# Attention of four heads at once: P times V in four column tiles, and softmax sums by pair sums on Pool

### What does this kernel compute?

```
x   = x + tanh(g_xattn) * attention(layernorm(x), ctx, ctx)   # B 16, S 512, D 512, 16 heads of 32
        scores = (Q K^T) / sqrt(32); attn = softmax(scores)   # Q, K, V projected, with biases
        out = (attn V, heads side by side) @ w_o.T + b_o
x   = x + tanh(g_ffn) * moe(layernorm(x))                     # 8 experts, 2 for each token, SwiGLU, hidden 1024
```

### What does the change do?

P times V is made for a group of four heads: for each key block, four matmuls with the 32 columns of V alone, each in a column tile of its own, all in one bank of PSUM. They go into two bursts of eight matmuls for a group. Pool adds p_exp of key blocks 0 and 1, and of 2 and 3 (presum, 128x512 elements, eight for a group). A third burst of eight matmuls multiplies these pair sums by ones, and leaves the sums in turn_ps, a bank shared with the transpose of the maxima. ScalarE copies O and the sums once for a group each. O needs no DMA to be stacked, the sums one for a group. The copies of V into v_ones go. The slots of the output projection and of what follows it move back by three, the reciprocal by three (to slot 0 of the second head of a group), the multiplication by the reciprocals by three.

```
-        v_in = sb("v_in", [P, KB, HALF * HD])
-        v_ones = [sb(f"v_ones_{i}", [P, KB, HALF, 2 * HD]) for i in range(2)]
+        v_half = [sb(f"v_half_{i}", [P, KB, HALF * HD]) for i in range(2)]
         m_cols = sb("m_cols", [P, 2, GH * KB])
         m_rows = sb("m_rows", [GH * KB, 2, P], F32R)
-        p_exp = sb("p_exp", [P, 2, 2, KB, S])
-        staged = sb("staged", [P, 2, S])
-        o_pack = sb("o_pack", [P, 2, S])
+        p_exp = sb("p_exp", [P, GH, KB, S])
+        p_sum = sb("p_sum", [P, GH + 1, 2, S])
+        staged_o = sb("staged_o", [P, 2, S])
+        staged_s = sb("staged_s", [P, S])
...
-        PROJECT_AT = [divmod(27 + 4 * t + g, KB) for t in range(TT) for g in range(NG)]
-        RESIDUAL_AT = [divmod(31 + 4 * t, KB) for t in range(TT)]
-        MOMENTS_AT, *NORM_AT = [divmod(44 + n, KB) for n in range(3)]
-        TURN_AT = [divmod(48 + k, KB) for k in range(KT)]
-        X2T_AT = [divmod(48 + k, KB) for k in range(KT)]
-        LOGITS_AT = divmod(53, KB)
-        TAKE_LOGITS_AT, TURN_LOGITS_AT, SCORES_AT, EXP_AT, MASK_AT = [divmod(55 + n, KB) for n in range(5)]
+        PROJECT_AT = [divmod(30 + 4 * t + g, KB) for t in range(TT) for g in range(NG)]
+        RESIDUAL_AT = [divmod(34 + 4 * t, KB) for t in range(TT)]
+        MOMENTS_AT, *NORM_AT = [divmod(47 + n, KB) for n in range(3)]
+        TURN_AT = [divmod(51 + k, KB) for k in range(KT)]
+        X2T_AT = [divmod(51 + k, KB) for k in range(KT)]
+        LOGITS_AT = divmod(56, KB)
+        TAKE_LOGITS_AT, TURN_LOGITS_AT, SCORES_AT, EXP_AT, MASK_AT = [divmod(58 + n, KB) for n in range(5)]
...
-                def stack_pair():
-                    i = (h - 5) % H // 2
-                    n = (h - 5) // GH
-                    part, w = n % 2, i % 2
-                    if w == 0:
-                        at_least(sp, o_norm_ready, NG * b + n - 1)
-                        sp.sem_inc(group_begun, 1)
-                    sp.wait_ge(o_staged, pairs_before(b, h - 5) + 1)
-                    for t in range(2):
-                        sp.dma_start(o_pack[HD * (2 * w + t):HD * (2 * w + t) + HD, part, :],
-                                     staged[2 * HD * t:2 * HD * t + HD, w, :]).then_inc(o_stacked[w], 16)
-                    sp.dma_start(sums[2 * TT * w:2 * TT * w + 2 * TT, part, :], staged[HD:P:2 * HD, w, :]).then_inc(sums_stacked[w], 16)
+                def stack_sums():
+                    n = h // GH - 2
+                    part = n % 2
+                    sp.wait_ge(sums_staged, NG * b + n + 1)
+                    sp.sem_inc(v_begun, 1)
+                    at_least(sp, recip_done, NG * b + n - 1)
+                    sp.dma_start(sums[:, part, :], staged_s[0:P:HD, :]).then_inc(sums_stacked[part], 16)
...
-                if h % 2 == 1 and head_exists(b, h - 5):
-                    stack_pair()
+                if h % GH == 0 and group_exists(b, h // GH - 2):
+                    stack_sums()
...
-                if h % GH == 0 and group_exists(b, h // GH - 2):
+                if h % GH == 1 and group_exists(b, h // GH - 2):
                     spread_recip()
...
-                if h in (1, 6) and not tail:
-                    i = h // 6
-                    pool.wait_ge(v_loaded, 16 * (2 * b + i + 1))
-                    at_least(pool, pair_done, PAIRS * b - PAIRS // 2 * (1 - i))
-                    pool.sem_inc(v_begun, 1)
-                    pool.tensor_copy(v_ones[i][:, :, :, 0:HD], v_in[:].rearrange("p k (h c) -> p k h c", c=HD)).then_inc(v_ready[i], 1)
                 for kb in range(KB):
+                    if kb == 0 and head_exists(b, h - 3):
+                        presum(b, h - 3, 1)
+                    if kb == 2 and head_exists(b, h - 2):
+                        presum(b, h - 2, 0)
                     if group_exists(b, n):
-                        if h % GH == 1 and kb == 3:
+                        if h % GH == 2 and kb == 2:
                             part = n % 2
-                            group_stacked(pool, o_stacked, 32, G)
+                            pool.wait_ge(o_staged, G + 1)
                             pool.wait_ge(recip_spread[part], 16 * groups_of_parity(b, n))
                             at_least(pool, ot_lo_ready, G)
-                            pool.tensor_tensor(o_t[:], o_pack[:, part, :], recip_rows[:, part, :], ALU.mult).then_inc(o_norm_ready, 1)
-                        if h % GH == 3 and kb == 0:
-                            g = (h // GH - 2) % NG
+                            pool.tensor_tensor(o_t[:], staged_o[:, part, :], recip_rows[:, part, :], ALU.mult).then_inc(o_norm_ready, 1)
+                        if h % GH == 3 and kb == 3:
+                            g = n % NG
...
+            def presum(b, h0, a):
+                n, j = divmod(h0, GH)
+                pool.wait_ge(exp_done, KB * (H * b + h0) + 2 * a + 2)
+                at_least(pool, summed, NG * b + n - (1 if j == 0 else 0))
+                pool.sem_inc(group_begun, 1)
+                pool.tensor_tensor(p_sum[:, sum_slot(n, j), a, :], p_exp[:, j, 2 * a, :], p_exp[:, j, 2 * a + 1, :], ALU.add).then_inc(presummed, 1)
...
-                        if kb == 0 and h % 2 == 0:
-                            at_least(act, pair_done, pairs_before(b, h - 2) - 1)
-                        act.activation(p_exp[:, (h - 2) // 2 % 2, h % 2, kb, :], st_ps[:, kb % 2, :], ACT.Exp,
-                                       scale=SCALE).then_inc(exp_done, 1)
-                    if kb == 0 and h % 2 == 1 and head_exists(b, h - 5):
-                        i = (h - 5) % H // 2
-                        act.wait_ge(pair_done, pairs_before(b, h - 5) + 1)
-                        at_least(act, o_stacked[i % 2], 32 * (NG * b + (h - 5) // GH))
-                        at_least(act, sums_stacked[i % 2], 16 * (NG * b + (h - 5) // GH))
-                        act.activation(staged[:, i % 2, :], pv_ps[:], ACT.Copy).then_inc(o_staged, 1)
+                        n, j = divmod(h - 2, GH)
+                        G = NG * b + n
+                        if j == 0:
+                            at_least(act, pv_done, KB * (G - 1) + kb + 1)
+                        if kb % 2 == 0:
+                            at_least(act, presummed, 2 * GH * (G - 1) + 2 * j + kb // 2 + 1)
+                        act.activation(p_exp[:, j, kb, :], st_ps[:, kb % 2, :], ACT.Exp, scale=SCALE).then_inc(exp_done, 1)
+                    if kb == 3 and h % GH == 2 and group_exists(b, h // GH - 1):
+                        n = h // GH - 1
+                        act.wait_ge(pv_done, KB * (NG * b + n + 1))
+                        at_least(act, o_norm_ready, NG * b + n - 1)
+                        act.activation(staged_o[:, n % 2, :], pv_ps[:], ACT.Copy).then_inc(o_staged, 1)
+                    if kb == 3 and h % GH == 3 and group_exists(b, h // GH - 1):
+                        n = h // GH - 1
+                        act.wait_ge(summed, NG * b + n + 1)
+                        at_least(act, sums_stacked[(n - 1) % 2], 16 * groups_of_parity(b, n - 1))
+                        act.activation(staged_s[:], turn_ps[:], ACT.Copy).then_inc(sums_staged, 1)
...
-                    if h % GH == 0 and kb == 1 and group_exists(b, h // GH - 2):
+                    if h % GH == 1 and kb == 0 and group_exists(b, h // GH - 2):
                         n = h // GH - 2
                         part = n % 2
-                        group_stacked(dve, sums_stacked, 16, NG * b + n)
+                        dve.wait_ge(sums_stacked[part], 16 * groups_of_parity(b, n))
                         at_least(dve, recip_spread[part], 16 * groups_of_parity(b, n) - 16)
                         dve.reciprocal(recip[:, part, :], sums[:, part, :]).then_inc(recip_done, 1)
...
+                        at_least(pe, sums_staged, NG * b + n - 1)
                         pe.transpose(turn_ps[0:GH * KB, 0:P], m_cols[:, n % 2, :], ident).then_inc(m_turned, 1)
-                    if kb == 3 and h % 2 == 1 and head_exists(b, h - 3):
-                        pair_values(b, h, h - 3, 0)
-                    if kb == 3 and h % 2 == 0 and head_exists(b, h - 4):
-                        pair_values(b, h, h - 4, 2)
+                    if kb == 3 and h % GH == 1 and group_exists(b, h // GH - 1):
+                        group_values(b, h // GH - 1, 0)
+                    if kb == 1 and h % GH == 2 and group_exists(b, h // GH - 1):
+                        group_values(b, h // GH - 1, 2)
+                    if kb == 1 and h % GH == 3 and group_exists(b, h // GH - 1):
+                        group_sums(b, h // GH - 1)
...
-            def pair_values(b, h, h0, kb0):
-                i = h0 % H // 2
-                half, hv = divmod(2 * i, HALF)
-                par = h0 // 2 % 2
+            def group_values(b, n, kb0):
+                G = NG * b + n
+                half, first_head = divmod(GH * (n % NG), HALF)
                 if kb0 == 0:
-                    at_least(pe, o_staged, pairs_before(b, h0))
```

(68 more changed lines are left out.)

### What does the profiler show before the change?

The page is one execution under the profiler, slowest core; times in us unless marked ns, Lnnn a source line. Parts: engine busy times, 40 slices in busy tenths (PEclk is TensorE's granted clock), DMA queues, the critical chain, the costliest instruction groups (busy, mean ns, idle before and its releaser), DMA issues.

```text
span 4606.3 us, 73277 instructions
## 1 busy us (share of the span) xinstructions
PE 4392.1 (95%) x25418; PEld 3405.8 (74%) x25419; DVE 2010.6 (44%) x3935; ACT 1527.2 (33%) x2992; POOL 696.3 (15%) x542
## 2 busy tenths in 40 slices
PE   8999979999999999994999999999999999999999
PEld 7878834444444444442899999999999999999998
DVE  5555446666666666662323223233232232423322
ACT  2222224544444444441323223232232232323222
POOL 0000011222222222222102011102020020200100
PEclk9999979999999999996999999999999999999999
DMA  6666654544454455533212111213122131211111
GB/s 214 197 202 209 199 153 130 152 148 151 149 150 148 139 152 151 151 112 129 91 37 87 27 36 32 82 32 91 27 78 46 27 89 34 87 30 39 27 29 31
DMA packets 266601, 471.39 MB, mean 102 GB/s; under 512 B 47175, under 2 KB 67015, under 8 KB 266568
## 3 DMA queue, kind: packets, MB, share of 16 engines
q1 hardware_dynamic: 223528, 349.86, 25.9%
q0 software_dynamic: 43040, 121.13, 10.1%
HBM read 276.23 MB, written 176.82 MB: 98 GB/s over the span
## 4 chain that ended last, share of the span: by engine, by line
PE 52%; DMA 0%; DVE 0%; issue 0%; SPq 0%; ACT 0%; POOL 0%; ACTq 0%; POOLq 0%; DVEq 0%
PE up_ps L1365 11%; PE up_ps L1367 11%; PE up_ps L1366 11%; PE down_ps L1379 6%; PE down_ps L1381 6%; PE down_ps L1380 6%; PE turn_m_ps L1349 1%; DMA rows<-pad 0%; DMA xg<-rows 0%; DMA ident_m<-in_ident_dram 0%; POOL out_dram L1205 0%; DVE up_lo L1307 0%; ACT L1247 0%; ACT up_hi L1247 0%; SPq L1168 0%
## 5 line engine op out<-in xcount | busy, mean ns | idle before, releaser
L1365 PE MATMUL up_ps<-xt_hi,up_hi 128*128 128x256 f32 x4416 | 1237.4, 280 | 5.5 <-DVE up_lo L1307 5.5
L1367 PE MATMUL up_ps<-xt_lo,up_hi 128*128 128x256 f32 x4416 | 1233.0, 279 | 0.0
L1366 PE MATMUL up_ps<-xt_hi,up_lo 128*128 128x256 f32 x4416 | 1232.7, 279 | 0.0
L795 DVE TENSOR_REDUCE m_cols<-smax_ps 128x1 f32<-128x512 f32 x1024 | 671.9, 682 | 498.5 <-PE smax_ps L946 496.2
L1365 PEld LDWEIGHTS up_ps<-xt_hi,up_hi 128*128 128x128 f32 x4416 | 829.5, 188 | 9.1 <-issue 5.9
L1367 PEld LDWEIGHTS up_ps<-xt_lo,up_hi 128*128 128x128 f32 x4416 | 830.9, 188 | 0.0
L1366 PEld LDWEIGHTS up_ps<-xt_hi,up_lo 128*128 128x128 f32 x4416 | 826.7, 187 | 3.2
L722 ACT ACTIVATE p_exp<-st_ps 128x512 f32<-128x512 f32 x1024 | 593.0, 598 | 705.3 <-PE st_ps L954 694.4
L1326 DVE TENSOR_TENSOR h_raw<-gated_half,up_ps 128x256 f32<-128x256 f32 x552 | 232.2, 421 | 1119.3 <-ACT gated_half L1266 1119.2
L946 PE MATMUL smax_ps<-kst,qst 96*128 96x512 f32 x1024 | 477.8, 467 | 79.0 <-DVE m_cols L795 67.5
L1266 ACT ACTIVATE gated_half<-up_ps 128x256 f32<-128x256 f32 x552 | 211.5, 383 | 946.0 <-PE up_ps L1367 944.9
(11 more groups left out here) (176 smaller groups left out, 5095.3 us busy)
## 6 DMA issues: line engine op xcount, KB each, us to landing
xg<-rows SPq DMA_DIRECT2D x70, 512.0 KB, 4.0
qst<-q_parts SPq DMA_DIRECT2D x128, 256.0 KB, 3.9
kst<-k_parts SPq DMA_DIRECT2D x128, 256.0 KB, 3.8
up_raw<-in_w_dram POOLq DMA_DIRECT2D x32, 1024.0 KB, 7.0
ctx_raw<-in_ctx_t_dram SPq DMA_DIRECT2D x16, 1024.0 KB, 6.8
x_tok<-in_x_dram SPq DMA_DIRECT2D x16, 1024.0 KB, 9.3
k_parts<-kst_hi SPq DMA_DIRECT2D x64, 256.0 KB, 6.2
k_parts<-kst_lo SPq DMA_DIRECT2D x64, 256.0 KB, 5.8
```

The source lines that it names most:

```text
L795: dve.tensor_reduce(m_cols[:, n % 2, KB * j + kb:KB * j + kb + 1], smax_ps[:, kb % 2, :], AX_X, ALU.max).then_inc(max_done, 1)
L1365: pe.matmul(out, up_hi[:, w, k, cols], xt_hi[:, k, :], start=(k == 0), stop=False)
L1366: pe.matmul(out, up_lo[:, w, k, cols], xt_hi[:, k, :], start=False, stop=False)
L1367: last = pe.matmul(out, up_hi[:, w, k, cols], xt_lo[:, k, :], start=False, stop=(k == KT - 1))
```

### What were the times without the change?

| | |
|---|---|
| time, median of 3 runs | 4616.23 us (4614.95 to 4619.06) |
| the profiled execution's own time | 4608.01 us |
| its span | 4606.3 us |
| PE busy over the span | 4392.1 us (95%) |
| DVE, ACT, POOL busy over the span | 2010.6, 1527.2, 696.3 us |
| 1200 to 1400 us, inside the attention: PE busy | 187.48 of 200.00 us |
| the same stretch: DVE, ACT, POOL busy | 126.16, 95.85, 49.98 us |

### What was predicted before the run?

TensorE was taken to set the attention's pace, shared with VectorE where no projection lies between the slots. About 110 us of gain less 20 of stall left near 90: 4526 us, range 4480 to 4585.

### What happened to the run time?

Change in run time: +1.2%.

The kernel after takes 4681.61 us (median; 4637.74 to 4683.18), the kernel before on the same chips 4614.95 us. The ratio is 1.0123, 95% interval 1.0101 to 1.0145: slower, by 47 to 67 us. Two of the seven runs of after took 4637.74 and 4647.59 us, the other five 4680 to 4683; why stays open. In the profiled executions nearly all of the loss lies in the attention: the last product with keys as rows ends at 2102.2 us of the span before and at 2175.6 us after, and what follows takes 2504.2 and 2506.0 us.

The account below looks back on a forecast made before the run.

Parts of the forecast that it names:

- What a burst costs: In the attention, a burst of two quads should take 1.86 to 2.26 us, three 5.6 to 6.8, against 7.44 now.
- What was to be given back: In the attention: about 20 us of stall from the later sums; Pool at about 17 us a group, nearly full.
- A stall at the reciprocal: VectorE's reciprocal, five slots behind the copy of the sums: half a us in many groups, about 20 us.
- the feared case: Pool's additions stretch to 1.6 us, Pool sets a group at about 20.6 us against 18.8, near 4730 us; slower 0.09.
- each burst that goes saves about its length: In an attention head without projection, a burst takes 1.86 us of 4.70, saved whether TensorE or VectorE is followed.

### Why was the prediction wrong?

The forecast was 4526 us, a gain of about 90; the kernel became slower, 4681.61 us against 4614.95.

**What a burst costs: right.** Three bursts of eight matmuls, four side by side in four column tiles, were priced at 5.6 to 6.8 us for a group of four heads, against 7.44 for the four bursts of before. They take 1.86 us each, 5.6 us; in the first batch, with nothing beside it, 69.40 us became 62.00, the full 1.85 us a group.

**What was to be given back: one term missed, one not needed.** A stall at the reciprocal was put at 20 us; after, VectorE waits 0.0 us there. Pool was counted as a load, about 17 us a group, nearly full but with slack; it had more slack than that, 59.81 us busy in a batch of 99.10, and its additions took 1.287 us, not the 1.6 of the feared case. What the sum left out, a term put at nothing without a reason, is what an addition of Pool does to VectorE while it runs. Operations of two chains of VectorE, the norm ahead of the experts and the routing mask that picks two experts for each token, which read and write SBUF, were held until Pool was done: one of 32 elements for each partition that takes 0.19 us lasted 0.96 us and ended 0.04 us after Pool's, and the norm's mean went from 541 to 1007 ns. Another, of 197 ns before, took 1281 beside Pool's subtraction for ot_lo (the low part of the normalized O), which the additions around it in the queue had pushed there. These chains gate TensorE, since it may be only two slots ahead of the maxima that VectorE takes behind them. With Pool's additions cut to 8 columns only beside norm and routing, a quarter of them, the mean batch fell from 99.0 to 92.2 us and the attention ended 99 us sooner; with all of them cut it was 92.2 as well. (Cut additions change the sums and the routing, so the attention alone is compared.) That is the first half of the loss. The timeline of the kernel before shows such a collision already, beside Pool's subtraction for ot_lo:

```profile
1440.42 1.28 POOL L685 TENSOR_TENSOR ot_lo<-o_t,ot_hi 128x512 fp32r<-128x512 f32 x1 [0.74 <-ACT ot_hi L741]
1440.60 1.16 DVE L889 TENSOR_TENSOR rt<-rt,cst 128x32 f32<-128x32 f32 x1
```

That operation, 0.19 us by itself, took 1.16 us; the prediction gave Pool eight more operations of that length a group and no price for this.

The Trainium skill (SBUF — State Buffer, Who interferes with whom) says it: a VectorE instruction with two SBUF inputs, or a tensor_scalar in a mode with two ports, and a GpSimd instruction that reads SBUF exclude each other for a whole instruction, and tensor_reduce does not contend. The traces agree: 0.19 against 0.96 us for an operation with two SBUF inputs, 682 and 683 ns for the maxima, a tensor_reduce. Which mode the norm's tensor_scalar runs in no trace here shows.

**The step that failed: "each burst that goes saves about its length".** It was read from a head without other work. At the end of a batch VectorE makes the routing mask, some 4 to 6 us, and there the place of the bursts counts. Before, a burst of 1.94 us covered the mask's beginning, TensorE then waited 3.79 us, the next burst came 1.9 us later, and the granted clock was at its lower level for 3.5 us. After, the three bursts of a group leave nine slots in a row bare, norm and mask lie in two such stretches of a batch, TensorE waited 5.63 us at the mask and then ran at a granted clock of 0.50 from 1485 to 1496 us, until the next burst; the granted clock of a whole batch fell from 0.98 to 0.86. Moving the burst of the sums by two slots, so that it stands right ahead of the norm and beside the mask, brought 4623.63 us, 58 us better with no work taken away; with Pool's additions cut as well, the mean batch went from 92.2 to 87.8 us. And an unneeded fourth burst of 1.85 us a group, 118 us of work, lengthened the kernel by 29 us only. That is the second half. How much of it is time that TensorE stands and how much the clock was not separated; the time at the lower clock fell with it, from 27.3 to 15.9 us a batch, and from 20.5 to 10.0 with the additions cut. Nor is a burst all that brings the clock back: behind the norm it rose at 1462.5 us, before the next burst at 1463.8.

The Trainium skill (TensorE: Matmul & The Clock Gate, HAM oscillation — how this bites in real kernels) describes waits, there for DMA, between stretches of matmuls that bring the clock down again each time. The trace of after agrees: in each of twelve batches the clock falls at the waits of the mask and of the norm, and once more at a wait of 0.67 us.

So the cause: of the 13.5 us that the mean batch of 99.0 us is above the 85.5 that were to be had (an estimate, 92.9 before less four times 1.86), 6.8 are Pool's additions beside VectorE's chains, 4.2 to 4.4 the place of the bursts; 2.3 stay open. The feared case had the side right and the reason wrong: Pool did not set the pace, its operations stopped another engine's.

### What carries over to other kernels?

Before work goes to an idle Pool, look for VectorE's SBUF operations that run at the same time and gate another engine; price the addition by what it stops, not by Pool's own time, and put it where VectorE works from PSUM (no run here tried that). A burst that is saved is worth its length only where nothing hides behind it: list what runs beside each burst, and when bursts become fewer, put the rest beside the long chains of the other engines.

### What did the runs show of the hardware that was not expected?

- A VectorE operation on four elements for each partition can take over a microsecond. With the burst of the sums two slots later, Pool's operations met other operations, among them two of the norm's moments (0.16 and 0.17 us before). Groups of that run from 900 to 2000 us, and one such meeting, beside an addition and beside the subtraction for ot_lo:

```profile
L841 DVE TENSOR_SCALAR small<-small 128x4 f32<-128x4 f32 x12 | 14.8, 1233 | 0.0
L839 DVE TENSOR_SCALAR small<-small 128x4 f32<-128x4 f32 x12 | 13.7, 1141 | 0.4
```

```profile
1036.81 1.29 POOL L684 TENSOR_TENSOR p_sum<-p_exp 128x512 f32<-128x512 f32 x1 [3.87 <-PE turn_ps L1003]
1037.00 1.14 DVE L839 TENSOR_SCALAR small<-small 128x4 f32<-128x4 f32 x1
...
1038.07 1.25 POOL L671 TENSOR_TENSOR ot_lo<-o_t,ot_hi 128x512 fp32r<-128x512 f32 x1
1038.12 1.23 DVE L841 TENSOR_SCALAR small<-small 128x4 f32<-128x4 f32 x1
```

- A busy TensorE at the lower clock looks like a full one: 10.96 of 11.00 us busy at a granted clock of 0.50. In these profiles the granted clock, and matmuls of 0.63 us in place of 0.40, tell it from full work.
